# Step orders written out for eight turns in place of one repeated list with lags: a four-layer graph network on one core

**Profiler page.** The page is one execution under the profiler, slowest core; times in us unless marked ns, Lnnn a source line. Parts: engine busy times, 40 slices in busy tenths (PEclk is TensorE's granted clock), DMA queues, the critical chain, the costliest instruction groups (busy, mean ns, idle before and its releaser), DMA issues.

```text
span 614.3 us, 10460 instructions
## 1 busy us (share of the span) xinstructions
PE 470.8 (77%) x3419; PEld 310.6 (51%) x3419; DVE 513.0 (84%) x1504; ACT 370.9 (60%) x990; POOL 103.5 (17%) x186
## 2 busy tenths in 40 slices
PE   2576977998899889988989899889898986831520
PEld 2442664466555655666557556655575544420320
DVE  3988729899999999999999899999998999689120
ACT  0374676655985598559864985598649952540230
POOL 5400010301000330042004200330042004003122
PEclk9976997699999999999998999999989997875555
DMA  8500020002000200020003000200000000000000
GB/s 303 194 1 1 2 86 1 1 2 86 2 2 1 97 8 2 1 99 7 2 0 100 6 1 2 98 8 1 1 14 6 2 1 14 5 0 9 9 6 15
DMA packets 6717, 18.31 MB, mean 30 GB/s; under 512 B 1792, under 2 KB 1920, under 8 KB 6144
## 3 DMA queue, kind: packets, MB, share of 16 engines
q1 hardware_dynamic: 4608, 15.48, 7.2%
q0 software_dynamic: 2048, 2.10, 1.1%
HBM read 15.48 MB, written 2.10 MB: 29 GB/s over the span
## 4 chain that ended last, share of the span: by engine, by line
issue 63%; POOL 14%; DVE 9%; PE 7%; ACT 4%; POOLq 0%; DVEq 0%; ACTq 0%
POOL out_dram L1099 10%; PE ring L442 3%; DVE hot L1479 2%; PE pna L445 2%; DVE slot L1479 2%; DVE deg L1143 1%; PE pna L442 1%; ACT m L839 1%; DVE slot L1404 1%; ACT QQ L887 1%; PE ring L445 1%; PE ring L655 1%; ACT wv L863 1%; POOL skp L1085 0%; POOL skp L1088 0%
## 5 line engine op out<-in xcount | busy, mean ns | idle before, releaser
L442 PE MATMUL ring<-hot,parts 128*128 128x328 bf16 (+3 forms) x768 | 139.8, 358 | 0.0
L1099 POOL DMA_INDIRECT out_dram<-xo,idx x64 | 63.9, 998 | 369.7 <-DVE xo L1445 352.7
L912 ACT ACTIVATE slot<-ring 128x512 f32<-128x512 f32 (+1 forms) x128 | 62.5, 525 | 30.4 <-PE ring L442 27.0
L442 PEld LDWEIGHTS ring<-hot,parts 128*128 128x128 bf16 (+1 forms) x768 | 55.4, 107 | 40.6 <-issue 4.3
L863 ACT ACTIVATE wv<-pna,rowP 128x64 f32<-128x64 f32 x128 | 27.9, 329 | 64.0 <-PE pna L442 64.0
L445 PE MATMUL ring<-emp,rowsel 112*128 112x512 bf16 (+1 forms) x128 | 45.5, 355 | 14.4 <-ACT slot L912 11.8
L1404 DVE TENSOR_TENSOR slot<-slot 128x128 f32<-128x128 f32 (+2 forms) x144 | 52.8, 420 | 1.9 <-ACT slot L912 0.2
L1479 DVE TENSOR_TENSOR hot<-slot 128x64 f32<-128x64 f32 (+5 forms) x136 | 49.2, 391 | 5.4 <-ACT slot L921 4.9
L1479 DVE TENSOR_TENSOR slot<-slot 128x64 f32<-128x64 f32 (+5 forms) x136 | 49.9, 396 | 0.0
L921 ACT ACTIVATE slot<-ring 128x384 f32<-128x384 f32 x64 | 32.7, 512 | 19.3 <-PE ring L442 18.9
L445 PE MATMUL ring<-sgnT,delta 32*128 32x512 bf16 (+2 forms) x48 | 17.2, 359 | 26.6 <-DVE slot L1492 23.3
(11 more groups left out here) (281 smaller groups left out, 1114.0 us busy)
## 6 DMA issues: line engine op xcount, KB each, us to landing
Cc<-adj_cols_dram SPq DMA_DIRECT2D x8, 512.0 KB, 3.8
R<-adj_rows_dram SPq DMA_DIRECT2D x8, 512.0 KB, 4.8
slot<-adj_rows_dram SPq DMA_DIRECT2D x4, 1024.0 KB, 12.4
xn<-x_nat_dram SPq DMA_DIRECT2D x8, 256.0 KB
out_dram<-xo,idx POOLq DMA_INDIRECT x64
weights<-wpack_dram SPq DMA_DIRECT2D x1, 608.5 KB, 8.2
biasr<-wrows_dram SPq DMA_DIRECT2D x1, 128.0 KB, 9.4
own_loop<-adj_diag_dram SPq DMA_DIRECT2D x1, 32.0 KB, 15.1
```

Source lines behind the costliest of these rows:

```text
L442: return mm(*a, start=False, stop=True, skip_group_check=True, **k)
L912: A(slot0[:, g, lo:hi], PG[ring["g0", t.n, 2 * g + j][0]][:, 0:hi - lo], ACT.Copy).then_inc(s["slot0"], 1)
L1099: nc.gpsimd.indirect_dma_start(out=out, out_offset=bass.IndirectOffsetOnAxis(ap=idx[t.n % ROWKEEP][:, g:g + 1], axis=0), in_=xo[:, g, :], ...
```

**Timings so far.**

- time, median of 3 runs: 621.03 us (616.45 to 621.21)
- span of the profiled execution: 614.3 us
- VectorE busy: 513.0 us (84%), 1504 instructions
- TensorE matmuls busy: 470.8 us (77%)
- ScalarE busy: 370.9 us (60%)
- GpSimd busy: 103.5 us (17%)

**Computes.**

```python
# 0: PNA: messages h_mod = W_pre [x_i, x_j]; mean, max, min, std over the neighbours, in three degree scalings
m     = concat([mean, mx, mn, std]); m_all = concat([m, m * amp, m * att])
x = layernorm(x + concat([x, m_all]) @ W_post + b_post)
# 1: graph convolution
x = layernorm(x + adj @ (x @ weight) + bias)
# 2: thin out nodes of many neighbours, then a weighted sum of three quantiles over the neighbours
sv    = sort(where(valid[..., None], x[:, None], big), axis=2)          # neighbours' values, per feature
agg   = sum(wt * (sv[lo] * (1 - frac) + sv[hi] * frac) for tau, wt in quantiles)
x = layernorm(x + (relu((x + agg) @ W1 + b1) @ W2 + b2) * mask)
# 3: row-normalized convolution with self loops
A     = adj + eye
x = layernorm(x + (A @ x) / A.sum(-1))
```

**Modification.** The five lists are written out: each entry now names its turn (`so:0-24@6` is part of the sort of turn 6), and `pipeline` follows the list once. The steps and their instructions are the same, and so are the waits inside them. The order differs between turns. In the first turns on VectorE, for instance, the pieces of `h2@0` stand between the steps `cm@1` to `z1@0`, `me@0` stands behind all of `h0@0`, and on ScalarE the second logarithm (`pre:1`) stands behind `e0:0@0` and not behind `e0:7@0`. The two PSUM buffers of the gathers are assigned by the order of TensorE's list, as before.

```diff
 TENSOR_ORDER = """
-    p2@-1 g0:0@-1 c6@-3 mt@-1 g0:1@-1 cr@-1 g0:2@-1 g0:3@-1 kc@0 g0:4@-1 g0:5@-1 g0:6@-1 lv@0 g0:7@-1
-    yl:0@-1 yr@0 wr:0@-2 pre:0@0 b3@-2 yl:1@-1 wr:1@-2 ap@0 wr:2@-2 xt@0 wr:3@-2 wr:4@-2 sm@0 wr:5@-2 qp@0
-    b1@-1 q1@0 b2@-1 c2:0@-2 q2@0 p1@0 c2:1@-2 ss@0 dt@0 c3@-2 va@0 g2:0@-1 g2:1@-1 g2:2@-1 g2:3@-1"""
+    kc@0 lv@0 xt@0 yr@0 ap@0 pre:0@0 sm@0 qp@0 q1@0 p1@0 q2@0 ss@0 dt@0 g0:0@0 va@0 p2@0 cr@0 mt@0 g0:1@0 g0:2@0
+    g0:3@0 g0:4@0 kc@1 g0:5@0 lv@1 g0:6@0 g0:7@0 yl:0@0 yr@1 yl:1@0 ap@1 xt@1 sm@1 qp@1 b1@0 q1@1 p1@1 b2@0 q2@1
+    b3@0 ss@1 dt@1 va@1 g2:0@0 g2:1@0 g2:2@0 g2:3@0 g0:0@1 p2@1 mt@1 cr@1 g0:1@1 g0:2@1 g0:3@1 kc@2 g0:4@1 g0:5@1
+    g0:6@1 lv@2 g0:7@1 yl:0@1 wr:0@0 yr@2 yl:1@1 wr:1@0 ap@2 wr:2@0 xt@2 wr:3@0 sm@2 qp@2 wr:4@0 wr:5@0 q1@2 p1@2
...
 SCALAR_ORDER = """
-    e0:2@-1 n3q@-3 e0:3@-1 e0:4@-1 e0:5@-1 e0:6@-1 mts@-1 e0:7@-1 pre:1@-1 ys:0@-1 ysb@0 pb@0 b3e@-2 n3r@-3
-    ys:1@-1 adj@0 n0q@-1 xs@0 kn@0 n0r@-1 qo@0 rp@0 b1e@-1 pm@0 up@0 n1q@-1 c2e:0@-2 pl@0 n1r@-1 k1@0 xh@-1
-    c2e:1@-2 dtc@0 xm@-1 ac@0 pre:0@3 xl@-1 y2e@-2 e2:0@-1 n2q@-2 e2:1@-1 n2r@-2 e2:2@-1 vt@0 e2:3@-1 sd@0
-    k2@0 xr@-2 e0:0@0 z3e@-2 e0:1@0 sg@0"""
+    xs@0 pb@0 pre:0@0 ysb@0 adj@0 kn@0 qo@0 up@0 pm@0 rp@0 pl@0 k1@0 ac@0 dtc@0 vt@0 k2@0 sd@0 sg@0 mts@0 e0:0@0
+    pre:1@0 e0:1@0 e0:2@0 e0:3@0 e0:4@0 e0:5@0 e0:6@0 e0:7@0 ys:0@0 pb@1 ysb@1 ys:1@0 adj@1 n0q@0 xs@1 kn@1 n0r@0
+    qo@1 b1e@0 up@1 pm@1 n1q@0 pl@1 n1r@0 rp@1 xh@0 k1@1 xm@0 dtc@1 xl@0 ac@1 e2:0@0 e2:1@0 e2:2@0 e2:3@0 vt@1 sd@1
+    k2@1 mts@1 e0:0@1 e0:1@1 e0:2@1 sg@1 e0:3@1 e0:4@1 e0:5@1 b3e@0 e0:6@1 e0:7@1 pb@2 ys:0@1 ysb@2 ys:1@1 adj@2
...
 VECTOR_ORDER = """
-    so:24-28@-2 z3@-3 so:28-32@-2 pre:3@-1 so:32-35@-2 gt@0 so:35-38@-2 n3d@-3 so:38-40@-2 tr:0@-1
-    so:43-44@-2 so:40-43@-2 P@0 so:44-47@-2 tr:1@-1 zf:0@-1 so:47-66@-2 n3x@-3 wg:0@-2 pre:0@0 zf:1@-1 nb@0
-    wg:1@-2 wg:2@-2 wg:3@-2 wg:4@-2 n0d@-1 pre:1@0 rw@0 wg:5@-2 n0x@-1 ag@-2 mp@0 pre:2@0 z1@-1 h2:0-2@-1
-    n1d@-1 h2:2-3@-1 n1x@-1 dr@0 r1@-1 h2:3-4@-1 ng@0 h2:4-6@-1 h0:0-3@0 r2@-1 h0:3-6@0 h2:6-8@-1 h0:6-7@0
-    h2:8-11@-1 em@0 h0:7-9@0 z2@-2 h0:9-12@0 me@0 n2d@-2 pre:5@-1 h0:12-13@0 we@0 pre:4@0 n2x@-2 cm@1
-    so:0-24@-1 pre:6@-2"""
+    cm@0 gt@0 P@0 pre:0@0 nb@0 pre:1@0 mp@0 rw@0 pre:2@0 em@0 dr@0 h0:0-3@0 h0:3-6@0 h0:6-7@0 h0:7-9@0 h0:9-12@0
+    h0:12-13@0 me@0 ng@0 we@0 pre:4@0 h2:0-2@0 cm@1 pre:3@0 gt@1 tr:0@0 P@1 tr:1@0 zf:0@0 h2:2-3@0 h2:3-4@0 zf:1@0
+    nb@1 mp@1 n0d@0 h2:4-6@0 n0x@0 h2:6-8@0 rw@1 h2:8-11@0 z1@0 n1d@0 n1x@0 dr@1 r1@0 em@1 ng@1 r2@0 pre:5@0
+    h0:0-3@1 me@1 h0:3-6@1 h0:6-7@1 h0:7-9@1 h0:9-12@1 h0:12-13@1 we@1 cm@2 so:0-24@0 so:24-28@0 so:28-32@0
+    so:32-35@0 gt@2 so:35-38@0 so:38-40@0 tr:0@1 so:43-44@0 so:40-43@0 P@2 so:44-47@0 tr:1@1 zf:0@1 so:47-66@0
+    wg:0@0 zf:1@1 wg:1@0 nb@2 mp@2 n0d@1 wg:2@0 wg:3@0 rw@2 n0x@1 wg:4@0 wg:5@0 ag@0 z1@1 h2:0-2@1 n1d@1 h2:2-3@1
+    n1x@1 dr@2 r1@1 h2:3-4@1 h0:0-3@2 h2:4-6@1 h0:3-6@2 r2@1 me@2 h2:6-8@1 ng@2 h2:8-11@1 h0:6-7@2 em@2 h0:7-9@2
+    h0:9-12@2 z2@0 we@2 n2d@0 h0:12-13@2 cm@3 n2x@0 so:0-24@1 pre:6@0 so:24-28@1 so:28-32@1 so:32-35@1 gt@3 z3@0
+    so:35-38@1 so:38-40@1 tr:0@2 so:43-44@1 n3d@0 so:40-43@1 P@3 so:44-47@1 tr:1@2 zf:0@2 so:47-66@1 n3x@0 zf:1@2
+    nb@3 wg:0@1 wg:1@1 mp@3 n0d@2 rw@3 wg:2@1 wg:3@1 n0x@2 wg:4@1 wg:5@1 ag@1 z1@2 h2:0-2@2 n1d@2 h2:2-3@2 n1x@2
...
+    so:32-35@6 so:35-38@6 so:38-40@6 tr:0@7 so:43-44@6 so:40-43@6 z3@5 so:44-47@6 tr:1@7 n3d@5 zf:0@7 so:47-66@6
+    n3x@5 wg:0@6 wg:1@6 zf:1@7 wg:2@6 wg:3@6 wg:4@6 n0d@7 wg:5@6 n0x@7 ag@6 z1@7 h2:0-2@7 n1d@7 n1x@7 h2:2-3@7 r1@7
+    h2:3-4@7 r2@7 h2:4-6@7 h2:6-8@7 h2:8-11@7 z2@6 n2d@6 n2x@6 so:0-24@7 so:24-28@7 so:28-32@7 so:32-35@7 so:35-38@7
+    so:38-40@7 so:43-44@7 so:40-43@7 z3@6 so:44-47@7 so:47-66@7 n3d@6 wg:0@7 wg:1@7 wg:2@7 wg:3@7 n3x@6 wg:4@7
+    wg:5@7 ag@7 z2@7 n2d@7 n2x@7 z3@7 n3d@7 n3x@7"""
 GPSIMD_ORDER = """
-    pre:2@0 pre:0@2 sk@0 pre:1@1 sc@-2 pre:3@-1"""
+    pre:0@0 pre:1@0 pre:2@0 sk@0 sk@1 pre:3@0 sk@2 sc@0 sk@3 sc@1 sk@4 sc@2 sk@5 sc@3 sk@6 sc@4 sk@7 sc@5 sc@6 sc@7"""
 SYNC_ORDER = """
-    lc@-1 lr@-1 lx@-1"""
+    lc@1 lr@1 lx@1 lc@2 lr@2 lx@2 lc@3 lr@3 lx@3 lc@4 lr@4 lx@4 lc@5 lr@5 lx@5 lc@6 lr@6 lx@6 lc@7 lr@7 lx@7"""
 
...
         def pipeline(order, part):
-            todo = parse(order)
-            low, high = min(x[2] for x in todo), max(x[2] for x in todo)
-            for number in range(-high, NG - low):
-                for name, which, lag in todo:
-                    if 0 <= number + lag < NG:
-                        part[name](Turn(number + lag), *which)
+            for name, which, number in parse(order):
+                part[name](Turn(number), *which)
```

More of the change, by code:

```diff
@@ new lines @@
+    g0:3@0 g0:4@0 kc@1 g0:5@0 lv@1 g0:6@0 g0:7@0 yl:0@0 yr@1 yl:1@0 ap@1 xt@1 sm@1 qp@1 b1@0 q1@1 p1@1 b2@0 q2@1
+    b3@0 ss@1 dt@1 va@1 g2:0@0 g2:1@0 g2:2@0 g2:3@0 g0:0@1 p2@1 mt@1 cr@1 g0:1@1 g0:2@1 g0:3@1 kc@2 g0:4@1 g0:5@1
+    g0:6@1 lv@2 g0:7@1 yl:0@1 wr:0@0 yr@2 yl:1@1 wr:1@0 ap@2 wr:2@0 xt@2 wr:3@0 sm@2 qp@2 wr:4@0 wr:5@0 q1@2 p1@2
+    b1@1 b2@1 c2:0@0 q2@2 c2:1@0 ss@2 dt@2 c3@0 b3@1 g2:0@1 g2:1@1 g2:2@1 g2:3@1 g0:0@2 va@2 g0:1@2 p2@2 c6@0 cr@2
+    g0:2@2 g0:3@2 kc@3 mt@2 g0:4@2 g0:5@2 g0:6@2 lv@3 g0:7@2 yl:0@2 yr@3 wr:0@1 yl:1@2 wr:1@1 ap@3 xt@3 wr:2@1 sm@3
@@ new lines @@
+    wr:3@1 qp@3 wr:4@1 wr:5@1 p1@3 q1@3 b1@2 q2@3 b2@2 c2:0@1 c2:1@1 ss@3 c3@1 dt@3 g2:0@2 va@3 g2:1@2 g2:2@2 g2:3@2
+    g0:0@3 p2@3 c6@1 cr@3 g0:1@3 kc@4 g0:2@3 g0:3@3 g0:4@3 mt@3 g0:5@3 b3@2 lv@4 g0:6@3 g0:7@3 yl:0@3 wr:0@2 yr@4
+    yl:1@3 wr:1@2 ap@4 xt@4 wr:2@2 sm@4 wr:3@2 wr:4@2 qp@4 wr:5@2 b1@3 p1@4 q1@4 b2@3 q2@4 c2:0@2 c2:1@2 ss@4 c3@2
+    dt@4 va@4 g2:0@3 g2:1@3 g2:2@3 g2:3@3 g0:0@4 g0:1@4 c6@2 p2@4 g0:2@4 cr@4 g0:3@4 kc@5 mt@4 g0:4@4 b3@3 lv@5
+    g0:5@4 g0:6@4 g0:7@4 yl:0@4 wr:0@3 yr@5 wr:1@3 yl:1@4 ap@5 wr:2@3 xt@5 wr:3@3 sm@5 wr:4@3 qp@5 wr:5@3 p1@5 q1@5
@@ new lines @@
+    b1@4 b2@4 q2@5 c2:0@3 c2:1@3 ss@5 b3@4 c3@3 dt@5 va@5 g2:0@4 g2:1@4 g2:2@4 g2:3@4 g0:0@5 c6@3 g0:1@5 p2@5 g0:2@5
+    g0:3@5 cr@5 g0:4@5 kc@6 g0:5@5 mt@5 lv@6 g0:6@5 g0:7@5 yl:0@5 yr@6 ap@6 yl:1@5 wr:0@4 wr:1@4 wr:2@4 wr:3@4 xt@6
+    wr:4@4 sm@6 wr:5@4 qp@6 b1@5 p1@6 q1@6 b2@5 c2:0@4 q2@6 c2:1@4 ss@6 dt@6 c3@4 va@6 g2:0@5 g2:1@5 g2:2@5 g2:3@5
+    c6@4 g0:0@6 p2@6 g0:1@6 cr@6 g0:2@6 mt@6 kc@7 g0:3@6 lv@7 g0:4@6 g0:5@6 g0:6@6 b3@5 g0:7@6 yl:0@6 wr:0@5 yr@7
+    yl:1@6 wr:1@5 ap@7 xt@7 wr:2@5 sm@7 wr:3@5 wr:4@5 qp@7 wr:5@5 p1@7 q1@7 b1@6 b2@6 c2:0@5 q2@7 c2:1@5 ss@7 dt@7
@@ new lines @@
+    c3@5 va@7 g2:0@6 g2:1@6 g2:2@6 g2:3@6 g0:0@7 g0:1@7 c6@5 g0:2@7 g0:3@7 g0:4@7 p2@7 g0:5@7 mt@7 g0:6@7 g0:7@7
+    yl:0@7 wr:0@6 wr:1@6 yl:1@7 wr:2@6 cr@7 wr:3@6 wr:4@6 wr:5@6 b3@6 b1@7 b2@7 c2:0@6 c2:1@6 c3@6 g2:0@7 g2:1@7
+    g2:2@7 g2:3@7 wr:0@7 wr:1@7 b3@7 c6@6 wr:2@7 wr:3@7 wr:4@7 wr:5@7 c2:0@7 c2:1@7 c3@7 c6@7"""
+SCALAR_ORDER = """
+    xs@0 pb@0 pre:0@0 ysb@0 adj@0 kn@0 qo@0 up@0 pm@0 rp@0 pl@0 k1@0 ac@0 dtc@0 vt@0 k2@0 sd@0 sg@0 mts@0 e0:0@0
+    pre:1@0 e0:1@0 e0:2@0 e0:3@0 e0:4@0 e0:5@0 e0:6@0 e0:7@0 ys:0@0 pb@1 ysb@1 ys:1@0 adj@1 n0q@0 xs@1 kn@1 n0r@0
+    qo@1 b1e@0 up@1 pm@1 n1q@0 pl@1 n1r@0 rp@1 xh@0 k1@1 xm@0 dtc@1 xl@0 ac@1 e2:0@0 e2:1@0 e2:2@0 e2:3@0 vt@1 sd@1
+    k2@1 mts@1 e0:0@1 e0:1@1 e0:2@1 sg@1 e0:3@1 e0:4@1 e0:5@1 b3e@0 e0:6@1 e0:7@1 pb@2 ys:0@1 ysb@2 ys:1@1 adj@2
+    n0q@1 xs@2 kn@2 n0r@1 qo@2 rp@2 b1e@1 up@2 pm@2 n1q@1 c2e:0@0 n1r@1 pl@2 c2e:1@0 xh@1 k1@2 xm@1 ac@2 xl@1 y2e@0
+    e2:0@1 n2q@0 e2:1@1 e2:2@1 dtc@2 n2r@0 e2:3@1 e0:0@2 vt@2 e0:1@2 sd@2 k2@2 xr@0 e0:2@2 sg@2 z3e@0 e0:3@2 e0:4@2
+    e0:5@2 mts@2 e0:6@2 n3q@0 b3e@1 e0:7@2 n3r@0 ys:0@2 ysb@3 pb@3 ys:1@2 adj@3 n0q@2 xs@3 n0r@2 kn@3 qo@3 rp@3
+    b1e@2 pm@3 k1@3 up@3 n1q@2 c2e:0@1 n1r@2 pl@3 xh@2 c2e:1@1 xm@2 ac@3 xl@2 y2e@1 dtc@3 e2:0@2 vt@3 e2:1@2 n2q@1
+    e2:2@2 n2r@1 e2:3@2 xr@1 e0:0@3 k2@3 sg@3 e0:1@3 z3e@1 e0:2@3 e0:3@3 sd@3 e0:4@3 e0:5@3 mts@3 e0:6@3 b3e@2 n3q@1
+    e0:7@3 n3r@1 ys:0@3 pb@4 ysb@4 ys:1@3 n0q@3 adj@4 n0r@3 xs@4 kn@4 qo@4 up@4 b1e@3 pm@4 rp@4 n1q@3 c2e:0@2 pl@4
+    n1r@3 k1@4 xh@3 c2e:1@2 xm@3 ac@4 dtc@4 xl@3 y2e@2 e2:0@3 n2q@2 e2:1@3 e2:2@3 n2r@2 e2:3@3 e0:0@4 sd@4 vt@4
+    e0:1@4 k2@4 e0:2@4 xr@2 sg@4 e0:3@4 z3e@2 e0:4@4 e0:5@4 e0:6@4 mts@4 e0:7@4 n3q@2 pb@5 n3r@2 ys:0@4 ysb@5 ys:1@4
+    adj@5 b3e@3 n0q@4 xs@5 n0r@4 kn@5 qo@5 up@5 b1e@4 pm@5 rp@5 pl@5 n1q@4 c2e:0@3 n1r@4 k1@5 xh@4 c2e:1@3 xm@4 ac@5
+    dtc@5 xl@4 y2e@3 e2:0@4 n2q@3 e2:1@4 e2:2@4 n2r@3 e2:3@4 vt@5 e0:0@5 xr@3 e0:1@5 e0:2@5 k2@5 e0:3@5 sg@5 z3e@3
+    sd@5 e0:4@5 n3q@3 e0:5@5 e0:6@5 mts@5 e0:7@5 ys:0@5 ysb@6 n3r@3 pb@6 b3e@4 ys:1@5 adj@6 n0q@5 xs@6 kn@6 n0r@5
+    qo@6 up@6 b1e@5 pm@6 rp@6 n1q@5 c2e:0@4 pl@6 n1r@5 k1@6 xh@5 c2e:1@4 xm@5 dtc@6 ac@6 xl@5 y2e@4 e2:0@5 n2q@4
+    e2:1@5 e2:2@5 n2r@4 e2:3@5 xr@4 vt@6 e0:0@6 sd@6 k2@6 e0:1@6 z3e@4 sg@6 e0:2@6 e0:3@6 e0:4@6 mts@6 e0:5@6 n3q@4
+    e0:6@6 e0:7@6 b3e@5 ys:0@6 ysb@7 n3r@4 pb@7 ys:1@6 n0q@6 adj@7 xs@7 n0r@6 kn@7 qo@7 rp@7 b1e@6 up@7 pm@7 n1q@6
```

(26 more changed lines are left out.)

**Predicted.** VectorE was taken to bound the middle, less tightly the start. About 4.5 us from the start, 5 us from six middle turns and nothing from the end made 9.5 us of 621.03: 611.5 us, range 601 to 621 us.

**Outcome.** The kernel now needs 4.1% more time.

The kernel with the written-out orders takes 645.91 us (median of 4 runs, 641.25 to 647.47) against 618.74 us before (4 runs, 615.08 to 621.21): the recorded ratio is 1.0409, with a 95% interval of 1.0342 to 1.0475 (the quotient of the two medians is 1.0439). It is slower by 4%. Each trace is one execution: the one after the change is the slowest of its four, the one before is among the faster of its four, and the one of the last experiment is the fastest of its ten, so the traces here differ by 31.6 us where the medians differ by 27.2 us.

A forecast was written before the change was run, and what follows sets the result against it.

The forecast's parts named there:

- As no instruction is added or taken away, the time can only come from waits.: Whole kernel: with the instructions unchanged, any gain must come from filled waits; 9.5 us of 621.03 in sum.
- The start: Turn 0 on VectorE: filled waits gain 2 and 3.5 us, delayed e0 copies lose about 1 us; about 4.5 us gained.
- Three waits of VectorE: Turn 0: me's 2.13 us wait gives 2 us; zf:1's 6.31 and z1's 3.38 us, with mp, give 3.5 us.
- One of the pieces counted: mp of turn 1, said to go ahead of z1 with h2's eleven pieces; counted in the 3.5 us.
- the second logarithm: Start: moving it forward delays the e0 copies a little, about 1 us lost.
- The middle: Six turns: VectorE has about 2.2 us a turn to give; 0.8 us a turn expected, 5 us over six turns.
- The later places of z2 and the earlier n0x: Middle: later z2, and n0x ahead of the last weighing steps, give TensorE and ScalarE room; expected 0.8 us a turn.
- The end: Last sort, dense layers and two norms: a chain with 11.66 us of waiting no other turn can fill; nothing expected.
- The strongest way to the other side: Middle: zf:1 holds up weighing, 2 us in six turns; earlier logarithm eats start's gain; about 633 us (slower by over 1%: 0.08).

The follow-up runs named there:

- the last experiment: The changed kernel with the old start on TensorE and ScalarE and extra matmuls in turns 1 to 7: 624.95 us, 1.0045 of the kernel before.

**Why the prediction was wrong.**

It foresaw 611.5 us, 9.5 us faster, and the kernel became 4% slower, 645.91 us against 618.74 us.

**The main cause.** TensorE runs g2, the gather of layer 2, at half clock in three turns of the middle and in the last one. With the new orders TensorE waits more just ahead of that gather (five waits, 4.1 us in all, in one turn looked at; two waits, 2.1 us, before the change), and the granted clock then stands at 0.51 for 14 to 17 us of unbroken work. Half a gather step takes 1.17 instead of 0.68 us, ScalarE's copies of it come late, and VectorE, which is busy 96% of a middle stretch in the kernel before, waits 5.5, 8.0 and 8.9 us in the three turns for these copies and for a norm whose steps stand between them on ScalarE.

That it is the clock and not the places of the steps was shown in three ways. Matmuls of no use, 13 a turn, were put into TensorE's waits ahead of g2 with no step moved: the three turns took 191.4 instead of 206.0 us, and VectorE's waits ahead of the sort in the middle one fell from 8.0 to 2.2 us. With no extra matmul, but the old order of TensorE and ScalarE in turn 0 alone (the old start), the clock happened to stay up in turn 1, and that turn took 63.1 us where the changed kernel, with the same steps in the same order, took 68.6 us. And the last turn took 88.5 us from its step z1, the addition behind the second layer, to the end with such matmuls, 95.6 us without. With the old start and extra matmuls in turns 1 to 7 the kernel took 624.95 us, 1.0045 of the kernel before (0.9998 to 1.0092).

That the waits on TensorE are what lets the clock fall is shown by counting. Seven traces have the new orders in turns 1 to 4 (one of them with p1, a step of TensorE, put back), which makes 28 such turns. In the 14 with extra matmuls no half-clock stretch stood at g2; in the 14 without, 11 had one of 13 us or more.

The Trainium skill's page "TensorE: Matmul & The Clock Gate" tells in "What's actually happening" that the clock has these two levels and follows how busy TensorE was of late, and in "A second HAM failure mode: psum-queue depth-cycling" that short idle times between groups of matmuls, when frequent enough, can switch it. The trace agrees: the longest single wait ahead of the three falls was 1.5 us.

**"As no instruction is added or taken away, the time can only come from waits."** This step failed first: it took the time of each instruction as fixed, and put TensorE's clock at nothing. The same 3419 matmuls were busy for 494.0 instead of 470.8 us. The profile before had the clock to hand: it was 0.79 to 0.90 in the stretches up to 120 us, 0.97 to 1.00 in the middle and 0.50 at the end. The prediction did not ask whether the middle's clock hung on the order that was about to change.

**The start, foreseen as 4.5 us gained.** It lost 5.4 us at z1 of turn 0. Three waits of VectorE were to be filled with 5.5 us of other work; they stayed for the most part (1.95, 5.64 and 2.14 us, before 2.13, 6.31 and 3.38 us), so they shrank by 2.1 us in all. One of the pieces counted, mp of turn 1, stood ahead of z1 before the change too. A wait that the prediction did not name ate more than that: VectorE's step gt of turn 1, ahead of the last two of these, waited 9.30 us for TensorE instead of 3.84 us. First the kernel after, then before:

```profile
70.94 0.27 DVE L1351 TENSOR_TENSOR gt<-relab,thr 128x112 bf16<-128x112 f32 x1 [9.30 <-PE relab L501]
```

```profile
62.92 0.28 DVE L1295 TENSOR_TENSOR gt<-relab,thr 128x112 bf16<-128x112 f32 x1 [3.84 <-PE relab L445]
```

What the prediction missed lay on the other two engines: of their new order it weighed only the second logarithm, at 1 us. With the old start on TensorE and ScalarE alone, gt waited 3.10 us and z1 came at 91.0 us (98.1 us with all of the change, 92.7 us before it). TensorE's first gather step stood ahead of its step va, and waited for VectorE; va, ScalarE's copies behind it, and so the first gather copy came 6.5 us late, and TensorE made what gt needs behind five late gather steps, where it had made it behind four. Timelines of the kernel after, TensorE's wait and then ScalarE's first gather copy, and below them that copy before the change:

```profile
46.92 0.61 PE L501 MATMUL ring<-emp,rowsel 112*128 112x512 bf16 x1 [3.36 <-DVE parts L1431]
```

```profile
61.37 0.93 ACT L968 ACTIVATE slot<-ring 128x512 f32<-128x512 f32 x2
```

```profile
54.85 0.93 ACT L912 ACTIVATE slot<-ring 128x512 f32<-128x512 f32 x2 [3.39 <-DVE rtmp L1144]
```

**The middle, foreseen as 0.8 us gained a turn.** Even with the clock held up by extra matmuls, the three turns took 188.7 to 191.4 us in four runs against 184.7 us before, 1.3 to 2.2 us a turn more. The later places of z2 and the earlier n0x did not shorten the turn. In turn 1 the extra matmuls are not what costs: with the old start and the clock up it took 63.1 us without them and 63.1 to 63.2 us with them, and 61.7 us before the change. The new order itself is 1.4 us worse there.

**The end, foreseen as unchanged.** It lost 6.3 us, the clock again (88.5 us with extra matmuls in the last turn, 95.9 us after the change, 89.6 us before). The chain of the last turn was read rightly as one that nothing fills, so work at half clock there is not hidden behind other work.

**The strongest way to the other side** was put down as VectorE's step zf:1 waiting 2 us for ScalarE in each of six turns. That wait did not come: behind turn 0 zf:1 waited 0.11 us at most. VectorE waited elsewhere, for the norm and ahead of the sort, in three turns, and TensorE's clock made these waits.

**Open.** What makes the clock fall in one turn and not in the next was not settled. The waits alone do not decide it: in turn 4 TensorE idled 2.49 us of the 12 us ahead of g2 both in the changed kernel, where the clock stayed up, and with the old start put back, where it fell; turn 1 did the reverse with 3.69 us in both. So which turns are hit, and with them some of the 27 us, may be chance from one execution to the next. Nor was it tried which of the moved steps opens the waits. Putting back one of them alone, p1 on TensorE, made a new wait of 4.14 us, and the one run took 653.48 us.

**What to carry to other kernels.**

Before an order is changed, look at the granted clock by stretch and at the waits of TensorE ahead of its longest run of matmuls: an engine that is not the bottleneck can turn into one when its short waits grow; here they went from 2.1 to 4.1 us, and half a gather step then took 1.17 instead of 0.68 us. When all engines' orders change together, cost each engine's list at the start of the program, where nothing runs ahead: one step that waits there holds all behind it, and here the first gather copy came 6.5 us late. A lost clock can be told from a bad order by useless matmuls in the gaps, with every step left in place.

**What was not expected of the hardware.**

Waits of 0.4 to 1.2 us, five within 12 us, were followed by 17 us at half clock although TensorE was busy 17.00 of 17.00 us in them; in the kernel before, two such waits of 1.22 and 0.89 us were not. The same steps with the same waits ahead of them ran at full clock in one execution and at half clock in another. Matmuls that do nothing, 0.22 us each, 13 in a turn, made a turn 5 us shorter.
